# DMA transposes for tokens and attention outputs in the first stage of a hybrid layer

## The diff under test

For token tiles 8 to 31 and for the outputs of blocks 0 to 6 the units LT and OT are gone; SyncE issues a DMA transpose from SBUF to SBUF instead, on the queue of the loads and stores. Token tiles 0 to 7 and the outputs of block 7 are transposed by TensorE as before. A block has 16 units, two for each pair: at steps 0 and 2 in short blocks and 1 and 4 in long ones (before: three, at 0, 1, 2 and at 0, 2, 5).

```diff
             if b == 0:
                 return [("Q", 1, o) for o in range(8)]
-            lt = [("LT", (b + 1) * BT + t) for t in range(BT)]
             qp = [("Q", b + 1, o) for o in range(8)]
-            ot = [("OT", b - 1, t) for t in range(BT)]
             wo = [("WO", b - 1, t, h) for t in range(BT) for h in range(2)]
             if b + 1 == NBLK:
-                return [None] * 3 + ot + wo + [("PT",), ("PS",), ("PB",)]
-            return lt + ot + [u for i in range(8) for u in (wo[i], qp[i])]
+                return [None] * 3 + wo + [("PT",), ("PS",), ("PB",)] + [None] * 2
+            return qp[0:3] + [u for i in range(5) for u in (wo[i], qp[3 + i])] + wo[5:]
 ...
-            at = (0, 1, 2) if KT[b] == 4 else (0, 2, 5)
+            at = (0, 2) if KT[b] == 4 else (1, 4)
 ...
-                    fill[(b, i // 3, at[i % 3])] = u
+                    fill[(b, i // 2, at[i % 2])] = u
 ...
+        e_lt = [Ev(ctx, f"y{i}", range(8 + i, 32, 4), 16) for i in range(4)]
+        e_ot = [Ev(ctx, f"y{i + 4}", range(i, 28, 4), 16) for i in range(4)]
 ... TensorE, ahead of the first Q or K unit of a block
-                        e_fe.wait_ge(t, ("LT", 4 * b + 3))
+                        if b < 2:
+                            e_fe.wait_ge(t, ("LT", 4 * b + 3))
+                        else:
+                            for i in range(4):
+                                e_lt[i].wait_ge(t, 4 * b + i)
 ... TensorE, ahead of a WO unit
-                    if h == 0:
+                    if h == 0 and b + 1 < NBLK:
+                        e_ot[tt].wait_ge(t, 4 * b + tt)
+                    elif h == 0:
                         e_fe.wait_ge(t, ("OT", b, tt))
 ... VectorE, norm(g)
+                if g >= 12:
+                    e_lt[g % 4].wait_ge(v, g - 4)
 ... VectorE, onorm(g, par)
+                if h == 0 and b >= 2:
+                    for i in range(4):
+                        e_ot[i].wait_ge(v, 4 * (b - 2) + i)
 ... SyncE
+            def tr_h(g):
+                if g % 4 == 0:
+                    e_fill.wait_ge(s_, ("Q", g // 4 - 2, 7))
+                e_nm.wait_ge(s_, g)
+                e_lt[g % 4].inc(s_.dma_start_transpose(
+                    out=hf[(g // 4) % 2][:, :, (g % 4) * 128:(g % 4 + 1) * 128],
+                    in_=htok[:, g % 4, :]), g)
+
+            def tr_o(b, tt):
+                if tt == 0:
+                    e_on.wait_ge(s_, (8 * b + 7, 1))
+                if b > 0:
+                    e_fill.wait_ge(s_, ("WO", b - 1, tt, 1))
+                e_ot[tt].inc(s_.dma_start_transpose(
+                    out=Of[:, :, tt * 128:(tt + 1) * 128],
+                    in_=Otok[b % 2][:, tt, :]), 4 * b + tt)
 ... SyncE, in the loop over the steps
+                if s[0] > 0 and s[1:] == (1, 0):
+                    for tt in range(BT):
+                        tr_o(s[0] - 1, tt)
                 if u is not None and u[0] == "WO" and u[3] == 1:
                     g = 4 * u[1] + u[2]
                     st(g)
                     ldr(g + 2)
                 if s in lns_nm:
+                    if lns_nm[s] < 32:
+                        tr_h(lns_nm[s])
                     ldx(lns_nm[s] + 4)
```

## The computation

```python
x = x + attn_a(layernorm(x), Wq, Wk, Wv, Wo)     # the stage of the change
x = x + ffn(layernorm(x), ...)
x = x + attn_b(layernorm(x), ...)
x = x + ffn(layernorm(x), ...)

def attn_a(h, Wq, Wk, Wv, Wo):                   # 16 heads of 64
    q, k, v = (heads(h @ W.T) for W in (Wq, Wk, Wv))
    for start in range(0, S, 1024):
        wq = q[:, :, start:end]; wk = k[:, :, :end]; wv = v[:, :, :end]
        scores = wq @ wk.T / 8, causal from the window's first query and key 0
        out[start:end] = softmax(scores) @ wv
    return merge(out) @ Wo.T
```

## Baseline

| | |
|---|---|
| median of 3 runs | 2193.29 us (2189.81 to 2205.94) |
| profiled execution, span of the slowest core | 2191.8 us (cores 2182.1 to 2191.8) |
| granted TensorE clock, both dies | 0.900 and 0.897 |
| TensorE / VectorE / ScalarE / GpSimd busy | 79% / 62% / 49% / 40% |
| chain that ended last: PE, DVE, issue, ACT, DMA | 53%, 12%, 11%, 9%, 4% |

### Its profile

How to read it: one execution, slowest core, us unless ns; L and a number is a source line. 1 busy time by engine, 2 the same in 40 slices (tenths; PEclk the granted TensorE clock), 3 DMA queues, 4 the chain that set the end, 5 groups by cost and what they waited for, 6 DMA issues and landing times.

```text
span 2191.8 us, 43542 instructions; the slowest of 8 cores (2182.1 to 2191.8 us)
## 1 busy us (share of the span) xinstructions
PE 1741.2 (79%) x14918; PEld 973.1 (44%) x14918; DVE 1358.6 (62%) x2316; ACT 1075.6 (49%) x1707; POOL 868.2 (40%) x747
## 2 busy tenths in 40 slices
PE   4979989999977653578888888888888887868756
PEld 2434444444444332244555554555555455534431
DVE  5355655655437643766667776666776666757747
ACT  0057566665736431255654555654555564535620
POOL 2001111110013103376666776666687666643200
PEclk9989999999879875789999999999999999988975
DMA  9514656754639978301122112212112211149779
GB/s 213 82 49 98 132 124 131 150 132 118 152 80 230 300 184 162 114 32 59 51 76 73 45 68 78 68 59 77 59 49 78 78 49 59 39 135 312 200 258 331
DMA packets 91193, 262.17 MB, mean 120 GB/s; under 512 B 13888, under 2 KB 22081, under 8 KB 90596
## 3 DMA queue, kind: packets, MB, share of 16 engines
q1 hardware_dynamic: 52404, 176.89, 25.0%
q0 software_dynamic: 33968, 65.72, 17.1%
q10 hardware_dynamic: 4608, 16.78, 2.2%
HBM read 232.00 MB, written 80.48 MB: 143 GB/s over the span
## 4 chain that ended last, share of the span: by engine, by line
PE 53%; DVE 12%; issue 11%; POOL 9%; ACT 9%; DMA 4%; POOLq 1%; DVEq 0%; ACTq 0%; SPq 0%
PE bF L1997 11%; PE aF L476 6%; PE aF L517 5%; PE bF L2007 4%; PE bF L2111 3%; ACT Wslot L576 3%; PE aO L532 3%; PE aS L552 3%; PE f_F L1075 3%; POOL htok L2573 2%; POOL xout L1902 2%; DMA Wslot<-aWv 2%; POOL xout L1898 2%; PE aF L484 1%; DVE b_m L2374 1%
## 5 line engine op out<-in xcount | busy, mean ns | idle before, releaser
L576 ACT ACTIVATE Wslot<-aS,cvals_s 128x1024 bf16<-128x1024 f32 (+3 forms) x384 | 327.8, 900 | 173.3 <-PE aS L552 172.6
L1997 PE MATMUL bF<-xout,Wslot 128*128 128x256 bf16 x2048 | 269.3, 291 | 23.2 <-ACT hfeat L2232 8.3
L1898 POOL TENSOR_TENSOR xout<-b_m,b_hf 128x1024 bf16<-128x1024 bf16 x128 | 250.0, 1964 | 63.5 <-DVE b_m L2374 63.1
L1997 PEld LDWEIGHTS bF<-xout,Wslot 128*128 128x128 bf16 x2048 | 204.1, 104 | 82.6 <-issue 46.7
L2374 DVE TENSOR_TENSOR b_m<-bB,b_xx 128x1024 bf16<-128x1024 f32 x128 | 155.4, 1215 | 57.8 <-PE bB L1959 55.8
L552 PE MATMUL aS<-aQf,aKf 64*128 64x512 bf16 (+3 forms) x768 | 133.8, 344 | 24.6 <-ACT Wslot L576 18.3
L532 PE MATMUL aO<-aVaug,Wslot 128*128 128x65 bf16 x2304 | 129.8, 199 | 26.4 <-DVE Wslot L658 24.5
L2232 ACT ACTIVATE hfeat<-bF 128x512 bf16<-128x512 f32 x128 | 76.2, 595 | 148.7 <-PE bF L1997 148.6
L2562 POOL TENSOR_TENSOR b_rk<-hfeat 128x1024 bf16<-128x1024 bf16 x32 | 69.9, 2184 | 193.2 <-ACT hfeat L2232 193.2
L2111 PE MATMUL bF<-Wslot,b_ygT 128*128 128x512 bf16 x512 | 133.0, 407 | 6.8 <-ACT b_vt L2239 4.9
L532 PEld LDWEIGHTS aO<-aVaug,Wslot 128*128 128x128 bf16 x2304 | 91.4, 100 | 83.8 <-issue 72.4
(11 more groups left out here) (354 smaller groups left out, 3776.4 us busy)
## 6 DMA issues: line engine op xcount, KB each, us to landing
xin<-x1d SPq DMA_DIRECT2D x64, 512.0 KB, 6.4
xin<-x SPq DMA_DIRECT2D x32, 512.0 KB, 7.4
xout<-x SPq DMA_DIRECT2D x32, 512.0 KB, 6.3
x1d<-xout SPq DMA_DIRECT2D x32, 512.0 KB, 4.1
x2d<-xin SPq DMA_DIRECT2D x32, 512.0 KB, 2.6
xin<-x2d SPq DMA_DIRECT2D x32, 512.0 KB, 3.3
x3d<-xin SPq DMA_DIRECT2D x32, 512.0 KB, 4.2
xin<-x3d SPq DMA_DIRECT2D x30, 512.0 KB, 8.9
```

What stands on the lines that cost most here:

```text
L576: e_ex.inc(a.activation(Pk[:, :, qo:512], psS[i % 2][:, :, 0:512 - qo], AF.Exp, bias=cvals[:, 1:2], scale=0.125), s)
L1898: return eng.tensor_tensor(dst, mm[:].rearrange("p (a o q) -> p a o q", a=2, o=2), hf[n % 2][:, 2 * s:2 * s + 2, :].unsqueeze(1).broadcast_to(
L1997: mm = t.matmul(ps[:, o * 256:(o + 1) * 256], w[:, dc, oc * 128:(oc + 1) * 128], mixb[:, sl, dc, :], start=(dc == 0), stop=(dc == NDC - 1))
```

## On the chip

Change in run time: +2.3%.

The changed kernel took 2247.3 us (median; 2191.82 us for the kernel before on the same chip), 1.0232 times the time before, 95% interval 1.0204 to 1.026: slower by about 51 us.

The account below looks back on a forecast made before the run. The prediction took TensorE as the attention stage's limit (busy 56.19 of 60 us). Its terms, -34 + 13 + 18 + 7 = +4 us, gave 2197 us, no real change, between 2168 and 2240.

Parts of the forecast that it names:

- -34 (transposes off TensorE): Attention stage: 52 units of eight transposes, 0.66 or 0.64 us each, leave TensorE, taken as the limit; 34 us gained.
- +31 (waits for transposes): Block turns: TensorE waits for DMA transposes, 13 us before Wo units and 18 us before Q units.
- +7 (mask): Long blocks: no unit stands at step 0 any more, which gave the mask time; 7 us added to waits of 13.5 us.
- Those of the Wo units: First Wo unit, pair 1: waits for transposed outputs, 3 us in three short blocks and 1 us in four long ones; 13 us.
- Those of the Q units: Three short-to-long turns: last token tile normalized one or two steps before the first Q unit; 6 us each, 18 us.
- the 6 us taken: SyncE queue: time for a 256 KB DMA transpose, taken from plain transfers (6.5 us) and 512 KB stores (4.1 us).
- The strongest way to a slower end: Ten block turns: crossbar transposes cost about 15 us each, waits some 8.5 us longer, time about 2282 us; no separate chance given.

## Review

### Why the prediction was wrong

The forecast was 2197 us, 2168 to 2240, as a sum of -34 (transposes off TensorE), +31 (waits for transposes) and +7 (mask); the kernel took 2247.3. The main cause of the measured outcome is that the DMA transposes are asked for too late for the units that need them: TensorE waits 44.5 us for them in ten waits, and the changed kernel without the transposes and these waits is 43 us faster (1.0035 times the time before, where the changed kernel is at 1.0232). Against the forecast they cost 12 us more (43 for 31), and a gain of 34 us did not come; together that is nearly all of the 47 us by which it missed.

The step that failed most is the gain. That TensorE was busy for 56 of 60 us, and that work taken off it therefore counts, read an average as a limit of every pair. The 52 units of transposes stood together in the first 8 of a block's 24 places for units, not evenly, and in long blocks ScalarE was nearly full there: in 8 us near the head of one it was busy for 7.74. With these units left out of the kernel before and nothing in their place, the time was 1.0005 times (0.9984 to 1.0026) what it was. So the 34 us were busy time and, where they stood, worth no time. TensorE's busy time fell by 10 us only (1731.2 against 1741.2), as what was left ran at a lower granted clock (0.62 against 1.00 in those 8 us; 0.880 and 0.885 against 0.900 and 0.897 on the two dies), and it waited 10 us more for the mask (34.5 against 24.5). In short blocks, which held 24 of the units, ScalarE was not full (9.52 of 15.80 us around the head of one), and of some 5 us of units in each only 1.3 to 2.0 us came back as time there; how much of the rest the lower clock took and how much the waits was not separated.

The waits for transposes had the right mechanism and mostly the right places, and the wrong size. Those of the Wo units (output projections) were forecast as 13 us, in seven waits of 1 or 3 us, and measured 13.2: that agreement is luck, since they were four waits, one of them 8.3 us. Those of the Q units (query projections) at the turn from a short block to a long one were forecast as three times 6 us; two were 10.3 us, the three together 25.3. At the turn from a long block to a short one no wait was forecast, and 6.0 us came. The median to landing was close to the 6 us taken (5.1 and 3.6 us). What was missed is that the transposes which are waited for are not median ones: that the last tile of a short block goes to the queue behind a store and a load of 512 KB each was foreseen, but priced at the same 6 us, and it took 10.0 and 10.7 us. Normalizing the tiles two pairs earlier took away all but 0.5 us of the Q units' 31.3 us, and about 25 us of time with them, though the transposes landed no sooner (11.3 us at worst).

The Trainium skill, page "DMA: Bandwidth & Descriptors", section "Latency and other measured facts", gives 261 GB/s as a bandwidth of a DMA transpose measured on one kernel; for 256 KB that is an estimate of 1.0 us. No run here shows that rate by itself. The waits are set by the time from issue to landing, 3.1 us at best and 10.7 and 12.7 at worst.

The mask was forecast at +7 us, because no unit stands at step 0 of a long block any more. The mechanism was there: the waits rose by 19.1 us, from 24.5 to 43.6, of which 10 come when the units of transposes are only left out (34.5) and 9 with the new places. In time, the new places cost about 7 us (1.0035 with them, 1.0005 without, both with no transposes; the intervals overlap), so in time the term came out near, with some luck: it was half of 13.5 us, the mask waits between 180 and 620 us, where the whole stage had 24.5. In the changed kernel a long pair in its steady run looks like this (TensorE, start, busy, and in brackets the idle time before):

```profile
340.96 0.23 PE L559 MATMUL aS<-aQf,aKf 64*128 64x128 bf16 x2 [0.32 <-ACT Wslot L583]
341.12 0.42 PE L539 MATMUL aO<-aVaug,Wslot 128*128 128x65 bf16 x8
341.54 0.77 PE L559 MATMUL aS<-aQf,aKf 64*128 64x512 bf16 x4
343.21 0.49 PE L539 MATMUL aO<-aVaug,Wslot 128*128 128x65 bf16 x11 [0.91 <-DVE Wslot L667]
343.54 1.89 PE L481 MATMUL aF<-hfeat,Wslot 128*128 128x512 bf16 x8
```

Both score steps run through at 341.54, then 0.91 us of waiting for the mask, and the unit of 1.89 us that could have filled it comes straight after. With the units at steps 0 and 4 the mask waits fell to 14.9 us. That edit alone was worth about 7 us, as the Q units came earlier and waited 16 us longer for transposes. With tiles asked for earlier, the first Wo unit one place later and the units at steps 0 and 4, the kernel took 2175.85 us, 0.9933 times the time before (0.991 to 0.9957). So two units for each pair, evenly spread, are no loss, and the transposes by DMA need not be one. This is also some 16 us below the kernel before with the units only left out (1.0005): part of the 34 us can be had, once the units that stay are spread over the places that came free and wait less for their transposes (15.4 us in all).

The strongest way to a slower end was told as transposes of 15 us each. It did not happen, for their medians are 5.1 and 3.6 us, and the slower end came from the sum's own terms. What stays open: of some 51 us, 43 hang on the transposes and about 8 on the layout without them. In the changed kernel without its transposes the long blocks 1, 3 and 5 took 77.7 to 79.5 us from first mask to first mask, where they took 73.2 to 74.6 in the kernel before, and the short blocks 2, 4 and 6 took 45.9 to 50.7, where they took 53.2 to 55.2: the layout moved time from short blocks to long ones. How its part divides into mask, exponentials and clock was not taken apart.

### What to carry to other kernels

Before busy time of a bottleneck engine is booked as a gain, read the very stretch where that work stands; if another engine fills it, or a wait sits next to it, leave the work out on the chip and see what the time does. When work goes to a queue, look for the last request before each consumer and for what is queued ahead of it; the median time to landing says little about that one. And a short unit between a producer and its consumer hides a latency: taking it out, or moving it one step, brings the wait back.

### What was not expected of the hardware

- The 52 transposes of 256 KB went in small packets: the queue of the loads and stores had 52,404 packets before and 107,316 after, 1056 more for each transpose, and 13.63 MB more, so some 250 bytes a packet. They still landed in 3.1 us at best.
- A transpose occupied its queue for 1.24 us at issue, a plain transfer of 512 KB mostly for 0.33 to 0.5 us. Behind a store and a load it took 5.07 us, and a group of four at one block turn 13.87 us together, while the DMA engines were fully busy (shares of 1.04 and 1.18).
- TensorE's granted clock did not stay up when work was taken away from it, in the kernel before with its 52 units of transposes left out: 0.62 in place of 1.00 in the 8 us told of above, where the engine did 71 matmuls in place of 105 and was busy for 6.98 us in place of 6.79. Over the whole execution, 34 us of units were left out and the busy time fell by 10 us.
